# Attention and feed-forward on eight cores: values ahead of two key heads in the first units, and values of a window as one block's plus the masked difference

### What does this kernel compute?

```python
q, k, v = x @ wq, x @ wk, x @ wv          # 32 query heads, 8 key/value heads, 128 wide
q, k = rope(q), rope(k)
scores = einsum(q, k) * 128 ** -0.5
allowed = (j <= i) & (j > i - 128)        # window of 128 keys
attn = softmax(where(allowed, scores, min))
x = layernorm(x + (attn @ v) @ wo)        # 512 wide
g = silu(lora(x, w1)) * lora(x, w3)       # 1376 wide
out = layernorm(x + lora(g, w2))
```

### What was edited?

The value product of a unit was P_own V_own + P_before V_before, with two masked copies of the transposed probabilities. It is now P V_before + mask(P) (V_own - V_before), where P is the unmasked copy; the difference of neighbouring blocks' values is taken on VectorE after the projection, and split into a high and a low part. Values are kept for two blocks instead of three, and there are two masks for each unit instead of four. Key heads 2 and 3 are projected in units 2 and 4 instead of 0 and 1, and the second pair of value heads in units 0 and 1 instead of 2 and 4. Projections of units 0 and 1 now start on the high parts of the weights alone. On VectorE the maximum of unit 0 comes ahead of the last drain before the units; in units 0 and 1 exponentials and normalisation come ahead of the key drains (in unit 0 ahead of all). The keys outside the sequence are masked by an addition instead of a predicated copy, and the reciprocals of the sums lie in PSUM.

```diff
-KEYS_AT = [-1, -1, 0, 1, 5, 7, 10, 13]
-VALUES_AT = [(-1, -1), (2, 4), (8, 9), (12, 13)]
+KEYS_AT = [-1, -1, 2, 4, 5, 7, 10, 13]
+VALUES_AT = [(-1, -1), (0, 1), (8, 9), (12, 13)]
...
+LOW_LAST = sum(len(fills_of(u)) for u in range(-1, 2))
...
-        outside_sb = sb(ctx, "outside_sb", [P, SUBS, P], i32)
+        outside_sb = sb(ctx, "outside_sb", [P, SUBS, P])
...
-        inv_sums = sb(ctx, "inv_sums", [P, SUBS])
...
+        inv_sums = ps_scores[:, PAIR * KEYS:PAIR * KEYS + SUBS]
...
@@ project(fill), TensorE
-                if f < len(fills_of(-1)):
+                if f < LOW_LAST:
                     pe.wait_ge(w_hi_done, CHUNK_NO[chunk] + 1)
...
@@ values(u), TensorE
-                pe.wait_ge(masks_done, 4 * (u + 1))
-                pe.wait_ge(v_split, V_NO[("v", g // 2, b)] + 1)
+                pe.wait_ge(pt_split, u + 1)
+                pe.wait_ge(v_split, j + 1)
...
-                three(ps_o[:, :], (v_hi[:, b, dims], v_lo[:, b, dims]), (masked[:, 1, :], masked[:, 3, :]), True, False)
-                three(ps_o[:, :], (v_hi[:, b + 1, dims], v_lo[:, b + 1, dims]), (masked[:, 0, :], masked[:, 2, :]), False, True)\
+                pe.wait_ge(diff_split, V_NO[("v", j, b)] + 1)
+                three(ps_o[:, :], (v_hi[:, b, dims], v_lo[:, b, dims]), (pt_hi[:, :, :].rearrange(flat), pt_lo[:, :, :].rearrange(flat)), True, False)
+                pe.wait_ge(masks_done, 2 * (u + 1))
+                three(ps_o[:, :], (diff_hi[:, b, j % 2, its], diff_lo[:, b, j % 2, its]), (masked[:, 0, :], masked[:, 1, :]), False, True)\
...
@@ mask(u), GpSimd
-                    for before in range(2):
-                        sign = -1 if before else 1
-                        pool.affine_select(
...
+                    pool.affine_select(
...
@@ drain of values, VectorE
+                        low(v_lo[:, :, dims], both, v_hi[:, :, dims].bitcast(f32), v_split)
...
+                        low(diff[:, 0, :], v_mid[:, :], both[:, 0, :], diff_done)
+                    else:
...
+                        low(diff[:, 1, :], values_view(f, 1)[:, 0, :], v_mid[:, :], diff_done)
...
@@ row_max(u), VectorE
-                    dve.copy_predicated(all_rows, outside_sb[:, :, :].rearrange("p (a b) c -> p a b c", b=PAIR),
-                                        none_before[:, :].unsqueeze(1).unsqueeze(1).broadcast_to([P, SUBS // PAIR, PAIR, P])
-                                        ).then_inc(halo_masked, 1)
+                    dve.tensor_tensor(all_rows, all_rows, outside_sb[:, :, :].rearrange("p (a b) c -> p a b c", b=PAIR), ALU.add)\
+                        .then_inc(halo_masked, 1)
...
@@ order of the work on VectorE
             for n, fill in enumerate(fills_of(-1)):
+                if n == len(fills_of(-1)) - 1:
+                    row_max(0)
                 drain(fill)
...
+                if u == 0:
+                    normalise(0)
+                    split_diff(0, slice(0, BLOCKS))
+                    for fill in keys:
+                        drain(fill)
+                    for chunk in places[0]:
+                        split_w(chunk)
+                else:
                     split_pt(u - 1)
...
+                    if u >= 2:
+                        split_o(u - 2)
+                    row_max(u)
+                    if u >= 2:
+                        for fill in keys:
+                            drain(fill)
+                    for chunk in places[0]:
+                        split_w(chunk)
+                    normalise(u)
+                    for fill in fills_of(u - 1):
+                        if fill[0] == "v":
+                            split_diff(fill[1], slice(fill[2], fill[2] + 1))
```

More of the change, by code:

```diff
@@ L209, in attention_and_ffn @@
         id_sb = sb(ctx, "id_sb", [P, P])
-        outside_sb = sb(ctx, "outside_sb", [P, SUBS, P], i32)
+        outside_sb = sb(ctx, "outside_sb", [P, SUBS, P])
         merging_sb = sb(ctx, "merging_sb", [P, PAIR, SUB], i32)
-        none_before = sb(ctx, "none_before", [P, P])
         cos_sin = sb(ctx, "cos_sin", [P, 2, SEEN])
@@ L221, in attention_and_ffn @@
         k_rot = sb(ctx, "k_rot", [P, KV_HEADS, SEEN])
-        v_hi = sb(ctx, "v_hi", [P, SEEN_BLOCKS, KV_HEADS * HEAD], f32r)
-        v_lo = sb(ctx, "v_lo", [P, SEEN_BLOCKS, KV_HEADS * HEAD], f32r)
+        v_hi = sb(ctx, "v_hi", [P, BLOCKS, KV_HEADS * HEAD], f32r)
+        v_lo = sb(ctx, "v_lo", [P, BLOCKS, KV_HEADS * HEAD], f32r)
+        v_mid = sb(ctx, "v_mid", [P, 2 * HEAD])
+        diff = sb(ctx, "diff", [P, BLOCKS, 2 * HEAD])
+        diff_hi = sb(ctx, "diff_hi", [P, BLOCKS, 2, 2 * HEAD], f32r)
+        diff_lo = sb(ctx, "diff_lo", [P, BLOCKS, 2, 2 * HEAD], f32r)
         swapped = sb(ctx, "swapped", [P, 2, BANK])
@@ L227, in attention_and_ffn @@
         sums = sb(ctx, "sums", [P, SUBS])
-        inv_sums = sb(ctx, "inv_sums", [P, SUBS])
         probs = sb(ctx, "probs", [P, SUBS, P])
-        pt_hi = sb(ctx, "pt_hi", [P, GROUP, P])
-        pt_lo = sb(ctx, "pt_lo", [P, GROUP, P])
-        masked = sb(ctx, "masked", [P, 4, BANK], f32r)
+        pt_hi = sb(ctx, "pt_hi", [P, GROUP, P], f32r)
+        pt_lo = sb(ctx, "pt_lo", [P, GROUP, P], f32r)
+        masked = sb(ctx, "masked", [P, 2, BANK], f32r)
         raw_ctx = ExitStack()
@@ L300, in attention_and_ffn @@
             sem("fill_done"), sem("halves_swapped"), sem("by_sin_done"), sem("by_cos_done"), sem("rotated"))
-        v_hi_done, v_split = sem("v_hi_done"), sem("v_split")
+        v_hi_done, v_split, v_mid_done, diff_done, diff_hi_done, diff_split = (
+            sem("v_hi_done"), sem("v_split"), sem("v_mid_done"), sem("diff_done"), sem("diff_hi_done"), sem("diff_split"))
         scores_done, row_merged, halo_masked, max_done, exp_done = (
@@ L443, in wait_bank @@
                 if before[0] == "v":
-                    pe.wait_ge(v_split, V_NO[before] + 1)
+                    pe.wait_ge(diff_done, V_NO[before] + 1)
                 else:
@@ L498, in project @@
                             for h in range(2 if kind == "q" else 1)]
-                for cols, operands in sums:
-                    if f >= len(fills_of(-1)):
+                if f >= LOW_LAST:
+                    for cols, operands in sums:
                         for k, (a, b) in enumerate(operands):
                             mm = three(ps[:, cols], a, b, k == 0, k == KD - 1)
-                        continue
+                else:
                     for n, (a_part, b_part) in enumerate(((0, 0), (0, 1), (1, 0)) if kind != "v" else ((0, 0), (1, 0), (0, 1))):
@@ L507, in project @@
                             pe.wait_ge(w_split, plain_no(chunk) + 1)
-                        for k, (a, b) in enumerate(operands):
-                            mm = pe.matmul(ps[:, cols], a[a_part], b[b_part], start=(n, k) == (0, 0), stop=(n, k) == (2, KD - 1))
+                        for h, (cols, operands) in enumerate(sums):
+                            for k, (a, b) in enumerate(operands):
+                                mm = pe.matmul(ps[:, cols], a[a_part], b[b_part], start=(n, h, k) == (0, 0, 0),
+                                               stop=(n, h, k) == (2, len(sums) - 1, KD - 1))
                 mm.then_inc(fill_done, 1)
@@ L537, in values @@
                 g, b = divmod(u, BLOCKS)
-                pe.wait_ge(masks_done, 4 * (u + 1))
-                pe.wait_ge(v_split, V_NO[("v", g // 2, b)] + 1)
+                j, pair = divmod(g, 2)
+                pe.wait_ge(pt_split, u + 1)
+                pe.wait_ge(v_split, j + 1)
                 if u:
                     pe.wait_ge(o_split, u)
-                dims = slice(g * HEAD, (g + 1) * HEAD)
-                three(ps_o[:, :], (v_hi[:, b, dims], v_lo[:, b, dims]), (masked[:, 1, :], masked[:, 3, :]), True, False)
-                three(ps_o[:, :], (v_hi[:, b + 1, dims], v_lo[:, b + 1, dims]), (masked[:, 0, :], masked[:, 2, :]), False, True)\
+                dims, its = slice(g * HEAD, (g + 1) * HEAD), slice(pair * HEAD, (pair + 1) * HEAD)
+                flat = "p h q -> p (h q)"
+                pe.wait_ge(diff_split, V_NO[("v", j, b)] + 1)
+                three(ps_o[:, :], (v_hi[:, b, dims], v_lo[:, b, dims]), (pt_hi[:, :, :].rearrange(flat), pt_lo[:, :, :].rearrange(flat)), True, False)
+                pe.wait_ge(masks_done, 2 * (u + 1))
+                three(ps_o[:, :], (diff_hi[:, b, j % 2, its], diff_lo[:, b, j % 2, its]), (masked[:, 0, :], masked[:, 1, :]), False, True)\
                     .then_inc(pv_done, 1)
@@ L745, in drain @@
                 if fill[0] == "v":
[L746 to L750, removed]
+                    j, part = fill[1:]
+                    if part == 0:
+                        both = values_view(f, BLOCKS)
+                        act.activation(v_hi[:, :, j * 2 * HEAD:(j + 1) * 2 * HEAD], both, ACT.Copy).then_inc(v_hi_done, 1)
+                        if j:
+                            act.wait_ge(diff_done, V_NO[("v", j - 1, 1)] + 1)
```

(93 more changed lines are left out.)

1 line of the change is left out of this document (removed).

### What does the profiler show before the change?

One profiled execution on the slowest core, in us unless ns is written; L12 is line 12 of the kernel. 1 busy time (PEld: TensorE's weight loads), 2 busy tenths in 40 slices (PEclk: granted clock), 3 DMA queues, 4 the chain that ended last, 5 costly groups with the idle time before them and its releaser, 6 DMA issues.

```text
span 245.8 us, 4353 instructions; the slowest of 8 cores (244.5 to 245.8 us)
## 1 busy us (share of the span) xinstructions
PE 235.0 (96%) x1558; PEld 213.0 (87%) x1558; DVE 191.2 (78%) x287; ACT 153.2 (62%) x330; POOL 126.5 (51%) x120
## 2 busy tenths in 40 slices
PE   7989969999999999999999999999999999999991
PEld 3889869898999989889999899888778999999981
DVE  2467995988989989989899898767587367777744
ACT  3576684697497576846965838537834364576552
POOL 0039998988859949949599577643300000000000
PEclk9999979999999999999999999999999999999999
DMA  6995652324435635355325520089881217871002
GB/s 174 285 296 181 183 159 89 127 90 136 163 86 173 179 120 163 103 173 178 116 85 167 179 85 4 0 236 297 233 265 49 85 56 199 260 218 69 0 0 85
DMA packets 12117, 35.30 MB, mean 144 GB/s; under 512 B 1472, under 2 KB 1856, under 8 KB 12096
## 3 DMA queue, kind: packets, MB, share of 16 engines
q1 hardware_dynamic: 11952, 34.90, 47.2%
q10 hardware_dynamic: 144, 0.13, 0.2%
HBM read 34.50 MB, written 0.52 MB: 142 GB/s over the span
## 4 chain that ended last, share of the span: by engine, by line
PE 49%; DVE 21%; issue 11%; ACT 10%; DMA 5%; SPq 1%; POOL 1%; POOLq 0%; ACTq 0%; DVEq 0%
DVE w_lo L963 8%; PE ps_proj L423 6%; PE ps_proj L425 6%; PE ps_proj L424 6%; DMA w_raw<-weights 5%; PE ps_outs L423 4%; PE ps_outs L425 4%; PE ps_outs L424 4%; PE ps_scores L522 4%; ACT probs L773 3%; PE ps_proj L509 3%; ACT w_hi L738 3%; DVE pt_lo L963 2%; PE ps_pt L532 2%; DVE o_lo L963 2%
## 5 line engine op out<-in xcount | busy, mean ns | idle before, releaser
L963 DVE TENSOR_TENSOR w_lo<-w_raw,w_hi 128x1024 fp32r<-128x1024 f32 (+1 forms) x54 | 77.0, 1433 | 9.1 <-ACT w_hi L738 8.9
L738 ACT ACTIVATE w_hi<-w_raw 128x1024 fp32r<-128x1024 f32 (+2 forms) x59 | 54.5, 947 | 6.3 <-DMA w_raw<-weights 5.9
L905 POOL TENSOR_TENSOR swapped<-swapped,cos_sin 128x512 f32<-128x512 f32 (+1 forms) x24 | 31.5, 1314 | 36.8 <-ACT swapped L759 23.2
L773 ACT ACTIVATE probs<-ps_scores,neg_max 128x128 f32<-128x128 f32 x64 | 22.7, 366 | 27.4 <-DVE neg_max L1034 27.3
L423 PE MATMUL ps_proj<-x_hi,w_hi 128*128 128x256 f32 (+1 forms) x128 | 39.0, 305 | 0.4 <-DVE w_lo L963 0.4
L424 PE MATMUL ps_proj<-x_lo,w_hi 128*128 128x256 f32 (+1 forms) x128 | 37.1, 290 | 0.0
L425 PE MATMUL ps_proj<-x_hi,w_lo 128*128 128x256 f32 (+1 forms) x128 | 37.1, 290 | 0.0
L921 POOL TENSOR_TENSOR q_rot<-by_cos,swapped 128x512 f32<-128x512 f32 x16 | 32.0, 1998 | 2.2
L931 POOL TENSOR_SCALAR_AFFINE_SELECT masked<-pt_hi 128x512 fp32r<-128x512 f32 x32 | 26.3, 843 | 12.1 <-ACT pt_hi L780 12.0
L423 PE MATMUL ps_outs<-w_hi,o_hi 128*128 128x512 f32 x64 | 25.8, 404 | 0.0
L424 PE MATMUL ps_outs<-w_lo,o_hi 128*128 128x512 f32 x64 | 25.3, 396 | 0.0
(11 more groups left out here) (180 smaller groups left out, 603.6 us busy)
## 6 DMA issues: line engine op xcount, KB each, us to landing
w_raw<-weights SPq DMA_DIRECT2D x43, 512.0 KB, 4.0
w_raw<-weights SPq DMA_DIRECT2D x12, 256.0 KB, 4.6
w_raw_late<-weights SPq DMA_DIRECT2D x7, 320.0 KB, 4.7
x_raw<-x_cols SPq DMA_DIRECT2D x4, 384.0 KB, 5.5
w_raw_late<-weights SPq DMA_DIRECT2D x3, 512.0 KB, 4.1
w_raw<-weights SPq DMA_DIRECT2D x4, 320.0 KB, 5.8
w_raw_late<-weights SPq DMA_DIRECT2D x3, 256.0 KB, 3.6
rows<-x_rows SPq DMA_DIRECT2D x1, 512.0 KB, 5.0
```

Of the source, the lines that this page charges most:

```text
L738: act.activation(w_hi[:, split_slot(chunk), 0:wide], raw(chunk, slice(0, P), slice(0, wide)), ACT.Copy).then_inc(w_hi_done, 1)
L773: e = act.activation(place, merged_row, ACT.Exp, bias=neg_max[:, s:s + 1], accum_out=sums[:, s:s + 1])
L905: pool.tensor_tensor(part, part, table, ALU.mult).then_inc(by_sin_done, 1)
L963: dve.tensor_tensor(out_, full, hi, ALU.subtract).then_inc(done, 1)
```

### How fast was the old version?

| | |
|---|---|
| time, median of 2 runs | 247.82 us (247.05 to 248.59) |
| profiled execution | 248.85 us, span of the slowest core 245.8 us |
| TensorE matmul | 235.0 us busy (96%) |
| VectorE | 191.2 us busy (78%) |
| ScalarE | 153.2 us busy (62%) |
| GpSimd | 126.5 us busy (51%) |
| masks on GpSimd (64) | 26.3 + 24.2 us |
| multiplication by the reciprocals (16) | 14.7 us, 919 ns each |

### What did the forecast say?

It took TensorE to bound the kernel from 44 us on, so only the start could gain: 4.5 us of waits and slow clock removed, 0.3 us given back, about -4.2 us, so 243.7 us (range 242.2 to 246.8).

### Faster or slower?

New time over old: 1.0081, so slower.

The changed kernel takes 250.21 us (median of 11 runs) against 247.95 us for the kernel before, run beside it (median of 10); the ratio is 1.0081 with a 95% interval of 1.0060 to 1.0102, so about 2.0 us slower. Ratios compare undisturbed runs alone: in some runs of every kernel but one, the kernel before too, the cores of a die had a lower clock and the time was near 264 us, and these are left out, which leaves the fifth experiment no time and the sixth a single one.

What follows compares the result with a forecast made beforehand.

Steps and rivals of the forecast that it cites:

- From 44 us on TensorE bounds the kernel and its work there is unchanged.: After the start: TensorE, busy for 10.00 of 10 us at 50 us, sets the time with the same products as before.
- Extra VectorE work costs nothing as long as it keeps up.: From 44 us on: taking and splitting the value differences on VectorE adds 0 us while VectorE keeps pace.
- The first probabilities near 31 us, and the end of the 2.12 us wait.: Unit 0: earlier maximum and normalisation give probabilities near 31 us, ahead of TensorE, so its 2.12 us wait goes.
- A wait of 0.5 to 1 us would stay.: Unit 1: VectorE limits; second probabilities come near 40 us, TensorE is ready near 39.5, leaving 0.5 to 1 us.
- the 0.36 us that were to go: Before 44 us: TensorE's 0.36 us wait ahead of the first key fill was to vanish.
- 2.0 us for the clock: Before 44 us: TensorE's slower stretch after its long wait, mean clock 0.83, was put at 2.0 us to be regained.
- Halving the masks relieves only GpSimd.: From 44 us on: fewer masks lighten GpSimd alone and do not shorten the time, as TensorE bounds there.
- Moving values ahead of two key heads only exchanges TensorE work: Early units: swapping these projections leaves TensorE's work at about 4.2 us either way.
- The way to the other side: Early units: VectorE, given about 1 us more per value-head pair, holds TensorE; a new 2 us wait drops the clock; 248.5 us.

Runs made afterwards that it cites:

- the fifth experiment: Changed kernel with the early split and x at its old address, without the low part of the first two pairs' value differences; no undisturbed time, base 247.08 us.
- the sixth: Changed kernel with the early split and x at its old address, key heads and values in the earlier kernel's order; 247.99 us in one run, base 247.08 us.

### Why was the prediction wrong?

The forecast was 243.7 us (242.2 to 246.8), 4 us faster; measured were 250.21 us and a ratio of 1.0081, about 2.0 us slower. **Two side effects, about 1 us each, in stages that the forecast held to be unchanged, are the main cause of the loss. And the forecast gain hardly came: the first stage, from the first scores to the fifth transposes of probabilities, is bounded by VectorE and got 0.4 us shorter where 4.2 were forecast.**

**A late wait.** The second value part of the last pair is projected in unit 13, and its difference was split on VectorE in unit 14, behind the normalisation. That one hangs on exponentials which stand behind a weight split on ScalarE, and its load lands anywhere between 160 and 165 us. TensorE waited up to 1.65 us on the slowest core, and the wait grew with the landing from core to core. The kernel before had loads as late (165.16 us on one core) and no wait. With the split moved ahead, and nothing else, the wait was gone on all cores and the stretch between the fifth and the fifteenth transposes of probabilities fell from 97.66 to 96.57 us. The ratio to the kernel before fell from 1.0081 to 1.0040, 1.0 us, with intervals that overlap.

**The place of the operands.** The new tiles moved y, the gate and their parts by 1568 bytes, and the 256-column matmuls of the feed-forward layer went from 113.5 to 117.2 ns apart on all eight cores: 57.95 us instead of 56.97 for that stage, at a granted clock of 1.00 and without any idle time. An unused tile of 32 bytes gave 113.5 ns and 56.92 us back. The same 32 bytes in the kernel before made it 0.8% slower. With the split ahead and the operands at their old addresses the ratio is 0.9984 (0.9946 to 1.0023), clear of the 1.0060 to 1.0102 of the change.

Point by point:

- *"From 44 us on TensorE bounds the kernel and its work there is unchanged."* This step failed. The number of matmuls was unchanged, their spacing was not; I counted instructions and never asked where their operands would lie. The slice at 50 us, TensorE busy for 10.00 of 10 us, was also that of one core: on cores 2 and 5 of the same run it was 9.20 and 8.86.
- *"Extra VectorE work costs nothing as long as it keeps up."* The condition was never tested against the order of the work. VectorE had time to spare near 160 us; the split was late because of what stood ahead of it in the queue.
- *The first probabilities near 31 us, and the end of the 2.12 us wait.* Right: the multiplication ended at 31.20 us, and TensorE came to it at 32.24 without a wait.
- *A wait of 0.5 to 1 us would stay.* Mis-sized. Four waits of 3.6 us in all came in the first units on the slowest core, and a fifth of 0.33 us for a drain replaced the 0.36 us that were to go. VectorE was busy for 25.1 of the 28 us from 24 to 52 us, after the change and before it on the same core, so that it, and not TensorE, is the bound: what it gives up in one wait it takes back in the next. With the low parts of the first differences left out, 1.0 us of work in three splits, the first stage shrank by 1.3 to 1.5 us on the four cores whose mean clock was 0.995 or more (the others give no comparison).
- *2.0 us for the clock.* Mis-sized. In the kernel before only cores 0, 1, 3 and 7 slowed after the 2.12 us wait (mean clock 0.83 from 30 to 40 us, against 1.00 on the other four). The other four reached the second transposes near 42 us instead of 44 and then waited 0.7 to 1.6 us for masks, so the first stage took 46.4 to 46.5 us on the slowed cores and 45.5 to 46.3 on the others. From the first transposes to the second core 0, which slowed, took 10.16 us and core 2 took 8.24, so up to there the 2.0 us were nearly right; at the end of the stage 0.1 to 1.0 us of it were left. The kernel before moved by 32 bytes had the wait and no fall of the clock on any core, and its first stage took 45.4 to 45.6 us. I took one core's stretch for the kernel's.
- Hence the first stage gained 0.4 us in the median of the cores (46.36 to 45.92) where 4.2 were forecast.
- *Halving the masks relieves only GpSimd.* Wrong on four cores. GpSimd's busy time fell from 126.5 to 98.8 us, and the wait for masks near 50 us on four cores went with it. Inside the first stage, which VectorE fills, that brought little.
- *Moving values ahead of two key heads only exchanges TensorE work.* True of TensorE and wrong for the stage. With the old order kept, the other two losses cured and the rest of the change in, the first stage took 44.39 us instead of 45.94, with VectorE busy for 38.7 us of it instead of 41.4 on one core. The next stage took 1.5 us more, and the kernel 247.99 us in one run against 247.08, so over all no gain is shown either way.
- *The way to the other side*, a new wait with a clock drop in the first units at 248.5 us, named waits that did come, but the clock stayed at 1.00 and the loss lay elsewhere.

### What carries over to other kernels?

When a change resizes any tile, compare the spacing of equal matmuls in a stage it does not touch; 32 bytes of place were worth 0.8% in the kernel before (0.3 to 1.3%). Put work that feeds TensorE on a helper engine's queue as soon as its input is there, not behind an operation that hangs on a load, and judge the slack by the core with the latest load. Before counting a removed wait as a gain, sum the busy time of the engine waited for over the whole stretch, on more than one core.

### What did the hardware show that I had not expected?

- Spacing of 256-column matmuls by the place of their operands: 113.5 ns (kernel before; changed kernel moved up by 32 or by 1568 bytes), 117.2 ns (changed kernel), 119.5 ns (kernel before moved up by 32 bytes). 512-column matmuls stayed at 231 to 235 ns in the attention, while the projections there went from 117.5 to 119.2 ns (256 columns) and from 173.1 to 176.4 ns (384 columns) in the kernel before moved up by 32 bytes. Which operand it is, and why two places 32 bytes off their neighbours differ, stays open.
- A weight split of 1024 columns on VectorE took 2.31 us when it began (31.72 us) while GpSimd was at a product from 31.56 to 32.94 us, and 1.22 us when it began (30.76 us) ahead of the same product, which then took 1.99 instead of 1.38 us. The Trainium skill (SBUF — State Buffer, "Who interferes with whom") says that a VectorE instruction with two inputs in SBUF contends with a GpSimd instruction that reads SBUF, and that the order of issue decides which one blocks. The traces here agree: in each case the one that came second took 0.6 to 1.1 us longer. The order of two queues thus moved a microsecond of VectorE's time in the stage that it fills.
- A 2.12 us wait of TensorE was followed by a lower granted clock on four cores of one run (mean 0.83 from 30 to 40 us, part of it at 1.2 GHz) and not on the other four, whose wait was as long (2.12 to 2.22 us). In the kernel before moved by 32 bytes, with waits of 2.06 to 2.08 us, it fell on none.
